# A fused attention and mixture-of-experts layer: who normalises, scales the gate columns, stacks the keys and loads the offsets

### What does this kernel compute?

```python
x = x + layernorm(attention(layernorm(x)))
x = x + layernorm(moe(layernorm(x)))

# attention: xn = layernorm(x) * gamma + beta;  q, k, v = xn @ w.T
#   qn = rmsnorm(q) * q_gamma * 64 ** -0.5;  kn = rmsnorm(k) * k_gamma
#   out = softmax(qn kn^T) v;  return out @ w_o.T + b_o
# moe: chosen = argmax(x @ gate_w.T);  return x + x @ expert_w[chosen].T
```

### Which lines change?

In the fronts, all groups but the first of each front are normalised by ScalarE as `x * rs + off`, with `off = -mean * rs` from VectorE. VectorE scales the gate columns instead of ScalarE. The keys are cast, transposed and copied in one stack, and DMAs from the sync queue copy each group's two halves to the other stack, exchanged; TensorE waits for them before the first head's scores. In the tail TensorE loads the offsets of four pairs with one call. The added waits not shown here order the new writers and readers of the same buffers.

```diff
@@ constants
+    AHEAD = 4
@@ sync
+            def turned_keys(b):
+                for gi in range(NG):
+                    a = swapped(gi * TG)
+                    sp.wait_ge(s_ke, b * NT + (gi + 1) * TG)
+                    sp.dma_start(keys(1 - a, slice(0, DH), gi), keys(a, slice(DH, P), gi)).then_inc(s_kc[gi], 16)
+                    sp.dma_start(keys(1 - a, slice(DH, P), gi), keys(a, slice(0, DH), gi)).then_inc(s_kc[gi], 16)
@@ scalar, squares(n, at, t)
-                    act.activation(x_gate[:, at, :], ps_VG[t % 2][:, D:], ACT.Copy,
-                                   scale=sd[:, n // TG % 2, t:t + 1]).then_inc(s_vh, 1)
+
+                def group_normal(g, gi):
+                    act.wait_ge(s_nf, g - g // NG)
+                    act.wait_ge(s_T, g)
+                    for t in range(TG):
+                        act.activation(xhat[:, t, :], x_all[:, gi * TG + t, :], ACT.Identity, bias=off[:, t:t + 1],
+                                       scale=rs[:, t:t + 1]).then_inc(s_xh, 1)
@@ scalar, high_qk(n, t)
-                    for first, at in ((0, 2 * DH), (H, 0)) if swapped(n % NT) else ((0, 0), (H, 2 * DH)):
-                        act.activation(qs[:, first:, at:at + DH], qn[:, first * DH:].rearrange("p (h d) -> p h d", d=DH), ACT.Copy).then_inc(s_hi, 1)
+                    hi = DH * swapped(n % NT)
+                    act.activation(qs[:, :, hi:hi + DH], qn.rearrange("p (h d) -> p h d", d=DH), ACT.Copy).then_inc(s_hi, 1)
@@ scalar, move_k(n, at)
-                    act.activation(k_T[:, :, :].rearrange("p a (h n) -> p h a n", h=H)[:, :, :, at * P:(at + 1) * P],
-                                   ps_TK.rearrange("p (h a n) -> p h a n", h=H, a=2), ACT.Copy).then_inc(s_ke, 1)
+                    act.activation(k_T[:, swapped(at), :].rearrange("p (h n) -> p h n", h=H)[:, :, at * P:(at + 1) * P],
+                                   ps_TK.rearrange("p (h n) -> p h n", h=H), ACT.Copy).then_inc(s_ke, 1)
@@ scalar, a_act
                             move_k(n - 2, at - 2)
                             move_q(n - 2, at - 2)
+                        if t == 0 and not last:
+                            group_normal(g + 1, gi + 1)
@@ vector
+                def normal_factors(g):
+                    dve.wait_ge(s_sd, g + 1)
+                    dve.wait_ge(s_xh, g * TG)
+                    dve.reciprocal(rs[:, :], sd[:, g % 2, :]).then_inc(s_dve, 1)
+                    dve.wait_ge(s_dve, g * LN_OPS + 2 * TG + 1)
+                    dve.scalar_tensor_tensor(out=off[:, :], in0=mv[:, :, 0], scalar=-1.0, in1=rs[:, :],
+                                             op0=ALU.mult, op1=ALU.mult).then_inc(s_nf, 1)
+                def gate_columns(n, at, t):
+                    dve.wait_ge(s_sd, n // TG + 1)
+                    dve.tensor_scalar(x_gate[:, at, :], ps_VG[t % 2][:, D:], sd[:, n // TG % 2, t:t + 1], None, ALU.mult).then_inc(s_xg, 1)
@@ vector, a_dve
                         sums(n, at, t)
+                        gate_columns(n, at, t)
...
                         if t == 0 and not last:
-                            group_normal(g + 1, gi + 1)
+                            normal_factors(g + 1)
@@ tensor, transpose_qk(n, t)
                 for h in range(H):
-                    for a in range(2):
-                        ins = pe.transpose(ps_TK[:, (2 * h + a) * P:(2 * h + a + 1) * P],
-                                           qs[:, H + h, a * DH:(a + 2) * DH], ident16[:, :])
+                    ins = pe.transpose(ps_TK[:, h * P:(h + 1) * P], qs[:, H + h, :], ident16[:, :])
@@ tensor, scores
+                                if h == 0 and qb == 0 and j % TG == 0:
+                                    pe.wait_ge(s_kc[j // TG], (b + 1) * 32)
@@ tensor, tail
-            def expert(q):
-                first = [pe.value_load(eoff[0:1, 2 * q + t:2 * q + t + 1], min_val=0, max_val=(NE - 1) * D) for t in range(tiles(q))]
+            def offsets(q):
+                return nc.values_load_multi_w_load_instructions(
+                    eoff[0:1, 2 * q:min(2 * (q + AHEAD), NPG)], [mybir.EngineType.PE], min_val=0, max_val=(NE - 1) * D,
+                    skip_runtime_bounds_check_because="the table is masked to (NE - 1) * D where it is made")[1]
+
+            def expert(q, first):
...
-                expert(q)
+                if q % AHEAD == 0:
+                    loaded = offsets(q)
+                expert(q, loaded[q % AHEAD * 2:q % AHEAD * 2 + tiles(q)])
```

More of the change, by code:

```diff
@@ L83, in build @@
         xhat = e_h16[:, 0:2 * TG * D].bitcast(f32).rearrange("p (t d) -> p t d", d=D)
-        qk_s = [a[:, 2048:2048 + 6 * H * DH].rearrange("p (h c) -> p h c", h=2 * H)
+        qk_s = [a[:, 2048:2048 + 4 * H * DH].rearrange("p (h c) -> p h c", h=2 * H)
                 for a in (e_h16, e_l16)]
@@ L125, in build @@
         mv = sb("mv", [P, TG, 2], f32)
-        rs = sb("rs", [P, TG], f32)
+        rs, off = (sb(n, [P, TG], f32) for n in ("rs", "off"))
         sd = sb("sd", [P, 2, TG], f32)
@@ L183, in build @@
         ps_TQ = bank(6).bitcast(f16)[:, 0:H * P]
-        ps_TK = bank(7).bitcast(f16)[:, 0:2 * H * P]
+        ps_TK = bank(7).bitcast(f16)[:, 0:H * P]
         ps_Y = [[bank(2 + i % 2 * 2 + t)[:, 0:DG] for t in range(2)] for i in range(NP)]
@@ L219, in build @@
         s_cast = [sem(f"s_cast{i}") for i in range(NHI)]
+        s_kc = [sem(f"s_kc{i}") for i in range(NG)]
         s_id, s_ones, s_wf, s_qg, s_q2 = sems("id ones wf qg q2")
@@ L227, in build @@
         s_dve, s_dq, s_eps, s_xh, s_ys, s_ss, s_qkn, s_lo, s_vl, s_qe, s_qs, s_mxD, s_nb = sems("dve dq eps xh ys ss qkn lo vl qe qs mxD nb")
+        s_nf, s_xg = sems("nf xg")
         s_El, s_Oev, s_root = sems("El Oev root")
@@ L266, in swapped, with keys @@
             return at * P // BANK % 2
+        def keys(a, rows, gi):
+            return k_T[rows, a, :].rearrange("p (h n) -> p h n", h=H)[:, :, gi * TG * P:(gi + 1) * TG * P]
         def groups(body):
@@ L315, in _ @@
                 sp.dma_start(raw_we[:, k], weT_k[:, k, 0:WSLOTS]).then_inc(s_we, 16)
+            def turned_keys(b):
[4 more added lines that the diff above has]
+                    sp.dma_start(keys(1 - a, slice(DH, P), gi), keys(a, slice(0, DH), gi)).then_inc(s_kc[gi], 16)
+            turned_keys(0)
             for e in range(WSLOTS, NE):
@@ L325, in _ @@
             for b in range(0, NB):
+                if b:
+                    turned_keys(b)
                 for i in range(NEF - 4):
@@ L501, in root @@
                     act.wait_ge(s_dve, g * LN_OPS + 2 * TG)
+                    if g > 1:
+                        act.wait_ge(s_xg, (g - 1) * TG)
                     act.activation(sd[:, g % 2, :], mv[:, :, 1], ACT.Sqrt, bias=eps[:, 1:2], scale=1.0 + LN_EPS).then_inc(s_sd, 1)
@@ L842, in sums @@
                     dve.tensor_reduce(ss[:, :], sq[t % 2].rearrange("p (h d) -> p h d", d=DH), AX.X, ALU.add).then_inc(s_ss, 1)
-                    dve.wait_ge(s_vh, 2 * n + 2)
+                    dve.wait_ge(s_vh, n + 1)
                     v = v_mm[:, at * H:(at + 1) * H, :]
@@ L856, in normal_qk @@
                         dve.wait_ge(s_lo, n - 1)
-                    if 2 * n - 2 > 0:
-                        dve.wait_ge(s_hi, 2 * n - 2)
+                    if n - 1 > 0:
+                        dve.wait_ge(s_hi, n - 1)
                     if n - 1 > 0:
@@ L865, in low_qk @@
                 def low_qk(n, at, t):
-                    dve.wait_ge(s_hi, 2 * n + 2)
+                    dve.wait_ge(s_hi, n + 1)
                     qs = qk_s[t % 2]
-                    hi = 2 * DH * swapped(at)
-                    dve.tensor_tensor(qs[:, :, DH:2 * DH], qk_n[t % 2].rearrange("p (h d) -> p h d", d=DH),
+                    hi = DH * swapped(at)
+                    lo = DH - hi
+                    dve.tensor_tensor(qs[:, :, lo:lo + DH], qk_n[t % 2].rearrange("p (h d) -> p h d", d=DH),
                                       qs[:, :, hi:hi + DH], ALU.subtract).then_inc(s_lo, 1)
@@ L984, in parts @@
                         dve.wait_ge(s_q2, end - 1 + k)
-                        dve.wait_ge(s_hi, 2 * (end - 1 + k))
+                        dve.wait_ge(s_hi, end - 1 + k)
                     if s == b * ALL + 2:
@@ L1290, in project @@
                     pe.wait_ge(s_gs, n // NT * NT)
+                if n - 1 > 0:
+                    pe.wait_ge(s_xg, n - 1)
                 products(ps_VG[t % 2], three(t % TG, wqkv_h, wqkv_l, 2 * D, 3 * D + NE, *y) + [(ones3[:, :], bq3[:, 2 * D:])]).then_inc(s_P, 1)
@@ L1302, in transpose_qk @@
                 for h in range(H):
-                    at = DH * swapped(n % NT)
-                    pe.transpose(ps_TQ[:, h * P:(h + 1) * P], qs[:, h, at:at + 2 * DH], ident16[:, :])
+                    pe.transpose(ps_TQ[:, h * P:(h + 1) * P], qs[:, h, :], ident16[:, :])
                 for h in range(H):
-                    for a in range(2):
-                        ins = pe.transpose(ps_TK[:, (2 * h + a) * P:(2 * h + a + 1) * P],
```

(5 more changed lines are left out.)

### What did one profiled run look like?

How to read it: one execution, slowest core, us unless ns; L and a number is a source line. 1 busy time by engine, 2 the same in 40 slices (tenths; PEclk the granted TensorE clock), 3 DMA queues, 4 the chain that set the end, 5 groups by cost and what they waited for, 6 DMA issues and landing times.

```text
span 721.2 us, 21758 instructions
## 1 busy us (share of the span) xinstructions
PE 608.3 (84%) x8765; PEld 421.9 (58%) x8765; DVE 596.4 (83%) x1161; ACT 546.0 (76%) x878; POOL 261.9 (36%) x425
## 2 busy tenths in 40 slices
PE   4788969989999999966688789999999999627882
PEld 2566736656655666854567456666666667524772
DVE  4998869888899988898999678888888887994883
ACT  3378989879888888775689978888888887643672
POOL 3134343333343342000466532323232321162775
PEclk9899999999999999998999999999999999968997
DMA  5920038979979889411010278888888885027421
GB/s 167 292 74 1 1 71 151 177 148 170 168 142 178 158 166 166 109 60 59 23 38 31 59 145 151 160 147 160 151 160 155 158 153 119 9 93 253 158 89 49
DMA packets 56313, 88.69 MB, mean 123 GB/s; under 512 B 6801, under 2 KB 25492, under 8 KB 56214
## 3 DMA queue, kind: packets, MB, share of 16 engines
q0 software_dynamic: 35088, 66.13, 47.9%
q1 hardware_dynamic: 20550, 21.17, 9.8%
q10 hardware_dynamic: 576, 0.00, 0.0%
HBM read 15.87 MB, written 14.66 MB: 42 GB/s over the span
## 4 chain that ended last, share of the span: by engine, by line
PE 45%; DVE 24%; ACT 10%; DMA 10%; issue 9%; POOL 1%; SPq 0%; POOLq 0%; DVEq 0%; ACTq 0%
PE banks L1383 15%; PE banks L1401 7%; PE banks L1402 6%; PE banks L1233 6%; PE banks L1403 6%; DVE e_l L994 5%; DMA e_x<-x_all 5%; DMA e_h<-e_f 3%; PE banks L1285 3%; DVE x_all L1053 2%; DVE e_h L831 1%; ACT e_f L596 1%; DVE ss L842 1%; DVE st L1066 1%; ACT k_T L549 1%
## 5 line engine op out<-in xcount | busy, mean ns | idle before, releaser
L994 DVE TENSOR_TENSOR e_l<-e_f,e_h 128x1024 f16<-128x1024 f32 x172 | 207.5, 1230 | 30.7 <-DMA e_h<-e_f 25.6
L596 ACT ACTIVATE e_f<-banks,nbias,c_ 128x1024 f32<-128x1024 f32 x172 | 199.4, 1201 | 39.5 <-PE banks L1383 37.5
L1383 PE MATMUL banks<-q_T,k_T 128*128 128x512 f16 (+1 forms) x1024 | 203.2, 382 | 5.4 <-DVE e_l L861 3.4
L1403 PE MATMUL banks<-v_mm,e_l 128*128 128x65 f16 x2048 | 202.0, 191 | 0.0
L1403 PEld LDWEIGHTS banks<-v_mm,e_l 128*128 128x128 f16 x2048 | 189.6, 99 | 0.0
L1401 PEld LDWEIGHTS banks<-v_mm,e_h 128*128 128x128 f16 x1376 | 126.1, 96 | 40.9 <-issue 25.4
L1401 PE MATMUL banks<-v_mm,e_h 128*128 128x65 f16 x1376 | 136.6, 193 | 6.2 <-DVE attn_x L1006 4.8
L440 POOL DMA_DIRECT2D e_h<-e_f x148 | 78.9, 533 | 172.7 <-ACT e_f L596 158.9
L1402 PE MATMUL banks<-v_mm,e_h 128*128 128x64 f16 x1376 | 136.1, 195 | 0.0
L1402 PEld LDWEIGHTS banks<-v_mm,e_h 128*128 128x128 f16 x1376 | 127.2, 97 | 0.1
L994 DVE TENSOR_TENSOR e_l<-x_all,e_x 128x1024 f16<-128x1024 f32 x84 | 102.6, 1237 | 21.5 <-DMA e_x<-x_all 19.3
(11 more groups left out here) (283 smaller groups left out, 1175.5 us busy)
## 6 DMA issues: line engine op xcount, KB each, us to landing
e_h<-e_f POOLq DMA_DIRECT2D x148, 256.0 KB, 3.8
e_x<-x_all POOLq DMA_DIRECT2D x72, 256.0 KB, 4.1
x_all<-x SPq DMA_DIRECT2D x12, 512.0 KB, 3.8
rows_d<-e_x SPq DMA_DIRECT2D x1, 5180.0 KB, 24.3
k_T<-rows_d SPq DMA_DIRECT2D x15, 259.0 KB, 5.9
q_T<-rows_d SPq DMA_DIRECT2D x5, 259.0 KB, 8.4
x_all<-weT SPq DMA_DIRECT2D x2, 512.0 KB, 9.1
x_all<-weT SPq DMA_DIRECT2D x4, 256.0 KB, 3.8
```

The costliest lines, as they stand in the source:

```text
L596: act.activation(whole[s % ALL % NEF], ps_S[s % ALL % 3], ACT.Exp, bias=bias_of(h, k // NT), scale=CESC).then_inc(s_E, 1)
L994: dve.tensor_tensor(low[s % ALL % NLO], whole[s % ALL % NEF], high[s % ALL % NHI], ALU.subtract).then_inc(s_El, 1)
L1383: ins = pe.matmul(ps_S[s % ALL % 3][:, c * BANK:(c + 1) * BANK], k_T[rows, 1 - c if cross else c, h * N + j * P:h * N + (j + 1) * P], q_T[ ...
L1403: ins = pe.matmul(o, low[s % ALL % NLO][:, at], v[:, 0:DH + 1], start=False, stop=j == NT - 1, skip_group_check=True)
```

### How fast was the old version?

| What | Value |
| --- | --- |
| time, median of 3 runs (lowest to highest) | 725.12 us (723.37 to 727.19) |
| profiled execution: own time, span | 722.96 us, 721.2 us |
| busy: TensorE, VectorE, ScalarE, GpSimd | 608.3, 596.4, 546.0, 261.9 us |
| first front, second front | about 41 to 106 us, 332 to 414 us |
| expert tail | about 650 to 721 us |

### What did the forecast say?

VectorE was taken to set the pace in the fronts and GpSimd the tail's end. Hand-over +4, gate scalings +2, lighter work -5 and tail -1.5 made about -0.5 us: 724.5 us, range 717 to 731 us.

### What happened to the run time?

Change in run time: +0.64%.

The changed kernel took 727.67 us (median of 21 runs) against 723.19 us of the kernel before (21 runs); the ratio is 1.0064, with a 95% interval of 1.0048 to 1.0080. The change made the kernel slower by 0.64%, about 4.5 us. One of the 21 runs of the changed kernel was slow, with 1961.87 us, and the ratio leaves it out. The profiled execution took 726.32 us, with a span of 724.6 us, 3.4 us more than the span before.

What follows compares the result with a forecast made beforehand.

Steps and rivals of the forecast that it cites:

- the wait that it named: Fronts, groups that hand over: VectorE waits through four normalisations on ScalarE, 2.0 us, and the next tile's squares, 0.60 us.
- VectorE sets the pace, and will wait 2.6 us for the squares: Second front's groups: VectorE, busy 16.40 of 18.00 us, sets the pace; it waits 2.6 us behind ScalarE's normalisations and squares.
- In place of 1.9 us, so 0.7 us lost per group, +4 us in all: Fronts: a 2.6 us wait replaces VectorE's 1.9 us of normalisations, about 0.7 us per group, six times: +4 us.
- Gate scalings add 1 us in each last group: Each front's last group: gate scalings moved to VectorE add 1 us, +2 us in the sum.
- The price of one: Fronts: one gate scaling, 0.28 us on ScalarE, was estimated at 0.15 us on VectorE.
- Lighter ScalarE and TensorE work gives back 5 us: Fronts: half the key copy, half the keys' transposes and one cast instruction less shorten other waits and front ends: -5 us.
- The part of 1.3 us for each front's end: Each front's end, where ScalarE makes the last two key copies, gets shorter by 1.3 us.
- The part of 0.4 us for each of the six other groups: Fronts' groups: lighter ScalarE and TensorE work shortens the other waits by perhaps 0.4 us a group.
- The keys' copies by DMA cost nothing: Fronts: the copies by DMA land long before the step that reads them; no term in the sum.
- GpSimd sets the end of the tail, so only about 1.5 us can be won there: Expert tail: GpSimd issues a scatter every 1.29 us and sets the end; only its few early waits shrink, -1.5 us.
- The strongest way to slower: Fronts: idle time does not shrink, so only hand-over and gate work count, about 729.5 us; chance of over 0.5% slower 0.23.

### Why was the prediction wrong?

The forecast was 724.5 us, 0.6 us under the 725.12 us then known of the kernel before. The kernel became slower, by 0.64% (ratio 1.0064, 1.0048 to 1.0080): 727.67 us against 723.19 us. Its range of 717 to 731 us held the time, and the wait that it named was the one at work, but two terms of its sum were mis-sized. The hand-over of the normalisation from VectorE to ScalarE cost more than forecast, and the lighter work on the keys gave back about half of what was forecast.

- The main cause of the slower time: the four normalisations stand on ScalarE ahead of the squares of the next tile, and VectorE, which sets the pace of the groups that hand over, waits for those squares. With the normalisation alone put back on VectorE the kernel took 721.05 us (ratio 0.9963, 0.9941 to 0.9984) instead of 727.67 us. With it kept on ScalarE but moved behind the squares and norms of the second tile it took 717.91 us (ratio 0.9924, 0.9897 to 0.9951). So the place in ScalarE's order costs the time, not the work. Both kernels are faster than the one before.
- The terms against the runs: with normalisation and gate columns both put back, so that the keys' one stack and the bulk offsets are all that is left, the kernel took 719.76 us, 3.3 us less than before. With the gate columns moved to VectorE as well it took 721.05 us, 1.3 us more, and with the normalisation handed over as well 727.67 us, 6.6 us more. The forecast had -6.5 us (-5 in the fronts, -1.5 in the tail), +2 and +4. By the intervals each measured step has some 1.5 to 2 us of play, so the gate columns' share is not clear of nothing.
- "VectorE sets the pace, and will wait 2.6 us for the squares": right. The trace shows waits of 2.62 us.
- "In place of 1.9 us, so 0.7 us lost per group, +4 us in all": this step failed. In the third group of the second front VectorE's four normalisations had taken 1.69 us (four times the mean of 475 ns counts overlapping parts twice), and the path after has `off` and the semaphore steps on top of the 2.62 us wait. From the reciprocal to the next sum it is 2.98 us after and 1.82 us before. In the six groups that hand over this stretch grew by 1.1 to 1.4 us in five; in the first group of the first front it shrank from 3.33 to 3.00 us, as VectorE's own four normalisations had taken 3.21 us there. That is 5.7 us in all in the profiles, and 6.6 us by the times of the runs.
- On the price of one normalisation the Trainium skill, "VectorE: DVE Perf Modes", section on the TRN2 errata, says that an operation on SBUF has a larger fixed cost on ScalarE than on VectorE; with its 224 and 58 cycles at 1.2 and 0.96 GHz, and one element per cycle, an estimate for 256 elements is 0.40 and 0.33 us. The trace agrees on the order, and has larger figures: four took 2.07 us on ScalarE, 0.52 each, and 1.69 us on VectorE, 0.42 each.
- "Gate scalings add 1 us in each last group": they added nothing there. With the gate columns on ScalarE the steps of the second front's last group were 3.55, 3.57 and 4.08 us, against 3.54, 3.58 and 4.06 us with them on VectorE; VectorE's idle time ahead of the first sum of that group was 0.41 us instead of 0.27 us and took the scaling up. In the groups that hand over they lengthened the first step by 0.13 us (7.65 and 7.78 us). The price of one, forecast as 0.15 us, was right: the next instruction starts 0.13 us later. With the gate columns back on ScalarE alone the kernel took 725.49 us (ratio 1.0040, 1.0017 to 1.0063), and the 2.62 us wait stood.
- "Lighter ScalarE and TensorE work gives back 5 us": this term failed too. With only the keys' one stack and the bulk offsets left of the change, the two fronts of the profile were together 2.5 us shorter than before (63.89 against 65.58 us and 72.15 against 72.95 us). The part of 1.3 us for each front's end came: 0.85 us in each last group and 0.45 us from its last squares to the first exponential. The part of 0.4 us for each of the six other groups did not: they gave 0.2 us together. Four of them were 0.3 us shorter from the third to the fourth sum, but in two the step from the second to the third sum was 0.4 us longer (3.39 against 2.95 us), and the second front's first group grew by 0.6 us. In all three TensorE ran at its lower clock for longer than before (below).
- "The keys' copies by DMA cost nothing": right as far as the trace shows. They landed 3.6 us after issue in the median, and the last of the first front was issued at 100.85 us, while the first score step that reads its keys feeds the thirteenth exponential, which began at 116.64 us.
- "GpSimd sets the end of the tail, so only about 1.5 us can be won there": the mechanism was right. TensorE's pairs went from 2.6 to 2.2 us apart, but the scatters stayed at one every 1.29 us, and from the last exponential to the end it was 117.44 us against 117.94 us; the four other kernels with the bulk load had 116.4 to 117.0 us.
- The strongest way to slower had been told as "the fronts' other waits do not shrink", with 729.5 us, 4.4 us over the 725.12 us. The kernel became slower by about as much, 4.5 us, but the agreement is luck: the other waits did shrink, by less than forecast, and the hand-over cost more.

Some of the profile's difference is not explained by this. The 0.95 us between the first attention stage and the second front also differs between kernels whose code is the same there (39.5 to 40.5 us), and 1.0 us of the second front's first group stands where TensorE ran at the lower clock (below).

### What carries over to other kernels?

Work taken off the pacing engine is won only if that engine does not then wait for it. Ask what the receiving engine has next in its queue: here two microseconds of work were put ahead of the one result that VectorE needed, while ScalarE had idled 0.9 us just before with that result's inputs ready. The same work behind that result turned a loss of 0.6% into a gain of 0.8%. And take the price of a step that is replaced from the timeline, first start to next start, not from the mean of an instruction's duration.

### What did the runs show of the hardware?

Four independent normalisations of 128x256 float32 back to back took 2.07 us on ScalarE, though the duration of each is 589 ns: neighbours overlap by some 0.1 us. On VectorE four took 1.38 to 3.21 us, 1.69 us in the group shown above, where neighbours overlap by 0.08 us.

TensorE's clock fell at the start of the second front. In the kernel before eight transposes there took 1.10 us, behind 3.09 us of idle time:

```profile
344.99 1.10 PE L1270 MATMUL banks<-ident,e_h 128*128 128x128 f32 x8 [3.09 <-DVE e_h L831]
```

After the change the idle time was 3.88 us and they took 1.97 us, and two 512-column products took 1.20 us where at full clock they take 0.71. TensorE's timeline after:

```profile
347.25 1.97 PE L1310 MATMUL banks<-ident,e_h 128*128 128x128 f32 x8 [3.88 <-ACT e_h L543]
...
351.41 1.20 PE L1325 MATMUL banks<-wqkv_h,y_h 128*128 128x512 f32 x2
...
356.60 0.71 PE L1325 MATMUL banks<-wqkv_h,n_h 128*128 128x512 f32 x2
```

The granted clock of the stretch 346 to 354 us is 0.50 in the windows view, which is 1.2 GHz of 2.4. The Trainium skill, "TensorE: Matmul & The Clock Gate", Part 1, lists these as the two states that one will see; the trace agrees, with 0.50 there and 1.00 from 358 to 362 us. The slow products lengthened one step: from the third to the fourth sum of that front it was 6.2 us, against 5.2 us in the kernel before and 4.9 us with the normalisation back on VectorE. It is no mark of the hand-over alone: with normalisation and gate columns both put back the step was 6.1 us, and with the normalisation later on ScalarE 5.9 us.

The lower clock also took back part of what the lighter work had won. Windows of the second front's third group (layout as above), in the kernel before and with normalisation and gate columns both put back:

```profile
380.00:384.00 4.00, 3.86 (x31) 3.10 (x31) 3.93 (x11) 3.24 (x8) 2.09 (x3) 1.00 0.10 35
...
380.00:384.00 4.00, 4.00 (x17) 3.08 (x17) 3.93 (x10) 1.64 (x5) 2.09 (x3) 0.57 0.14 44
```

At a granted clock of 0.57, a mix of the two levels over the window, ScalarE waited 0.87 us for TensorE's products ahead of the third tile's squares, and the step from the second to the third sum was 3.39 us instead of 2.95 us. In these two kernels and the one with the normalisation alone put back, that step took 2.9 to 3.1 us in the normalising groups behind each front's first where the clock was not lowered, and 3.4 to 3.8 us in those where it was. In the group shown TensorE had stood idle for 2.12 us until 379.09 us, just before the clock fell, against 1.81 us at the same place in the kernel before. No run holds the clock still, so it is not shown that the lighter work caused the falls.
